# First-pass scores of batch row 0 from fp32 rows in four row groups, with a new order on every engine

## The chip, the cores and the metric

One Trainium2 chip, 8 cores. Each core gets two of the sixteen batch rows, called row 0 and row 1 here, and runs the same program on them; no core talks to another. The metric is the device time of the slowest core in microseconds (us).

Engines, as the profile names them: PE is TensorE's matmul, PEld its weight load, DVE is VectorE, ACT ScalarE, POOL GpSimd, SP SyncE, which here only issues DMAs. A name with a q (ACTq, SPq) is that engine's queue: a DMA issue, or a wait, that the engine's instructions stand behind.

## The reference, cut to what matters

Two blocks, each attention and then a feed-forward part, under a modulated layer norm. What the change touches is the first attention: 16 heads of 8 numbers, 256 tokens.

```
h = layernorm(x) * (1 + ca) + sa
q, k, v = split(h @ Wqkv + bqkv)                 # 16 heads, dh = 8
scores = (q @ k.T + q @ shifted(rel_emb).T) / sqrt(8)
out = softmax(scores) @ v;  x = x + ga * (out @ Wout + bout)
h = layernorm(x) * (1 + cb) + sb
x = x + gb * moe_top4_of_16(h)                   # router, gate/up, down
h = layernorm(x) * (1 + ca') + sa'
x = x + ga' * holographic_attention(h)           # cumsum over time, sin/cos rotors
h = layernorm(x) * (1 + cb') + sb'
x = x + gb' * channel_mix(h)
```

## The kernel before

Everything is kept transposed: features on the 128 partitions, the 256 tokens of a row along the free axis. Each engine runs one list of calls, written out by hand at the end of its block (DVE's at the end of the file); semaphores tie them together. `need(engine, name, b, k)` waits until a named step of row b has been done k times. An engine runs its list strictly in order, so a call that waits holds all behind it.

Row b goes through these steps. `stats`, `moments` (DVE), `deviation` (POOL's pow), `normal` (DVE) and `head_1` to `head_5` (PE, ACT) make the normed input and project it to q and k, in fp32, one head number per group of 16 partitions; `head_6` makes v. The head dimension is only 8. So q and k are split into three bf16 parts each: `part` (ACT) takes the leading part, `rest` (DVE for row 0, POOL for row 1) the rest of it, `part_2` (ACT) the second part, `rest_2` the third. DMAs then spread these parts into `rows_b`, where one head's products of all part pairs lie on 104 partitions, 32 of them for the maximum and a one-hot code of the heads. `spread(b)` on SP issues q's copies, 9 for row 0 and 18 (q and k) for row 1; `spread_keys(0, m)` on ACT issues the 9 of k of row 0.

The attention takes two passes. **First pass**: `scores(b, n)`, n = 0 to 7, four heads and half of the queries each, four bf16 products on 104 partitions into 1024 columns of PSUM; `maxima(b, n)` (DVE, L1704) takes each query's maximum. Row 0 alternates between the two halves of `ring`, row 1 has one bank (`side`). Then `split_max` (DVE), `turn_max` (PE), `copy_max` (ACT, L1186) and `rows_of_max` (DVE) put the negated maxima into `rows_b`. **Second pass**: `scores_t(b, n)` (PE) gives the scores turned and less the maximum, `exps(b, n)` (ACT, L1195) the exponentials, `values(b, n)` (PE, L697) the products with v, 32 columns of weights a head in four column groups. `copy_values`, `turn_values` (L707), `attn_norm`, `attn_out_1`, `attn_tail`, `attn_out_2` (L721), `attn_tail_2` and `residual1` end the attention. `warm(n, bank)` is n products whose result nobody reads.

ACT also makes the rotor angles (`angles`, L1127 to L1132), a table for the exponentials (`exp_set`) and the heads' one-hot code of each row (`heads_hot`, L1113). DVE reduces the angles in `angles(c, half)`, c = 1 to 3, `angles_clip` and `angles_abs`; ACT turns them into sines and cosines (`rotor_sines`, `rotor_cosines`). POOL's `inverse_columns` makes a column of 1/sqrt(t), which PE's `turn_inv` (L557) spreads. `memory_weights` (DVE, L1616, L1618) scales wo and wk.

The rest: the router (`route`, `route_2`, `turn_scores`, `broadcast`), the experts (`gate_up` L779, `gate_clip`, `bend`, `up_first`, POOL's `expert_pair` L425, `last_first`, `down_pair` L795, `experts_out` L1797), the memory attention (`phases`, `phase_values`, `memory_a` to `memory_s` on DVE, `memory_in` and `memory_out` on POOL, `memory_wo` L834, `memory_end` L1878) and the channel mix (`mix_in`, `mix_1` to `mix_3`, `mix_out`).

## Time and profile before

| | |
|---|---|
| median of 3 runs | 218.35 us (217.46 to 218.42) |
| the profiled execution | 218.45 us |
| span of its slowest core (core 3) | 216.7 us |
| spans of the eight cores | 210.6 to 216.7 us |
| busy PE, PEld | 175.7 us (81%), 136.1 us (63%) |
| busy DVE, ACT, POOL | 164.8 us (76%), 120.0 us (55%), 80.3 us (37%) |
| chain that ended last | PE 52%, DVE 28%, issue 9%, ACT 5%, POOL 4% |

The profile is one execution, of its slowest core. Times of instructions count from that core's first instruction. Busy PE is modelled from pipelined products. "granted clock" is the share of TensorE's full speed, 2.4 GHz, that was granted in a stretch; the other level is 1.2 GHz. A wait is put down to what released it.

### The profile page before, as it was taken

The page shows a single profiled execution, that of the slowest core. Times are in us where ns is not written, and L with a number is a line of the kernel's source. Part 1 is how long each engine was busy: PE and PEld are TensorE (multiplying, and loading weights), DVE is VectorE, ACT ScalarE, POOL GpSimd, SP SyncE. Part 2 cuts the span into 40 slices and gives each one's busy share as a digit, 9 for nine tenths or more (in the row PEclk, how much of TensorE's full clock was granted, in tenths as well). Part 3 has the DMA queues.
Part 4 walks back from the last instruction along what each step waited for, and adds up shares of the span by engine and source line. Part 5 has one row for each costly group of instructions (what it writes and reads, how often), then busy time and mean ns, then how long its engine had stood idle before and what let it go on. Part 6 is the DMA issues. An engine that isn't in the chain of part 4 may idle for free.

```text
span 216.7 us, 2857 instructions; the slowest of 8 cores (210.6 to 216.7 us)
## 1 busy us (share of the span) xinstructions
PE 175.7 (81%) x950; PEld 136.1 (63%) x950; DVE 164.8 (76%) x315; ACT 120.0 (55%) x190; POOL 80.3 (37%) x73
## 2 busy tenths in 40 slices
PE   0289685889889999989999896595399966999892
PEld 0269472746655468887687775474378745888681
DVE  7766539745763988768985399999999999999231
ACT  3712179859236979579879979574245206250031
POOL 8101050000020002764037741807659965776010
PEclk9999999669996999999999999679569997699999
DMA  4802523598700000000000000000000000000000
GB/s 75 217 10 77 143 64 99 129 294 253 254 4 3 0 0 0 3 0 2 0 3 0 0 2 0 2 0 0 0 5 0 0 0 0 3 0 0 0 24 24
DMA packets 11887, 9.14 MB, mean 42 GB/s; under 512 B 1201, under 2 KB 10850, under 8 KB 11874
## 3 DMA queue, kind: packets, MB, share of 16 engines
q1 hardware_dynamic: 9984, 8.27, 13.6%
q10 hardware_dynamic: 1890, 0.70, 1.6%
q8 instruction: 7, 0.11, 0.2%
q14 instruction: 6, 0.05, 0.1%
HBM read 6.35 MB, written 0.26 MB: 31 GB/s over the span
## 4 chain that ended last, share of the span: by engine, by line
PE 52%; DVE 28%; issue 9%; ACT 5%; POOL 4%; DVEq 0%; POOLq 0%; ACTq 0%
PE ring L779 8%; PE pb L834 7%; PE pa L795 5%; DVE smax L1704 4%; PE ring L684 3%; DVE prod L1829 2%; PE pb L697 2%; PE pa L697 2%; POOL gsc L425 2%; PE side L809 2%; PE ring L735 2%; PE side L527 2%; PE side L655 2%; DVE ring L1848 2%; DVE pa L1848 2%
## 5 line engine op out<-in xcount | busy, mean ns | idle before, releaser
L779 PE MATMUL ring<-ht,wgu 128*128 128x256 f32 x128 | 30.6, 384 | 1.4 <-ACT upc L1258 1.0
L779 PEld LDWEIGHTS ring<-ht,wgu 128*128 128x128 f32 x128 | 24.4, 196 | 5.1 <-ACT gsc L1245 1.9
L834 PE MATMUL pb<-prod,wo 128*128 128x256 f32 x80 | 22.4, 428 | 0.3 <-POOL prod L442 0.3
L425 POOL TENSOR_TENSOR gsc<-gsc,rows 128x512 f32<-128x512 f32 x8 | 12.8, 1608 | 18.8 <-ACT gsc L1251 18.7
L834 PEld LDWEIGHTS pb<-prod,wo 128*128 128x128 f32 x80 | 17.0, 217 | 3.9 <-POOL prod L442 0.7
L398 POOL TENSOR_TENSOR rstd<-veps,mhalf 128x2 f32<-128x2 f32 x8 | 6.7, 838 | 31.4 <-DVE veps L1657 20.1
L442 POOL TENSOR_TENSOR prod<-prod,rotors 128x512 f32<-128x512 f32 x12 | 15.5, 1299 | 6.2 <-DVE prod L1842 4.8
L425 POOL TENSOR_TENSOR gsc<-gsc,sc_all 128x512 f32<-128x512 f32 x8 | 10.0, 1273 | 20.8 <-ACT gsc L1251 20.8
L795 PE MATMUL pa<-upc,wdown 128*128 128x256 f32 x64 | 17.7, 417 | 0.0
L434 POOL TENSOR_TENSOR prod<-o_raw,rotors 128x512 f32<-128x512 f32 x12 | 16.6, 1398 | 2.3 <-PE pb L834 1.9
L1245 ACT ACTIVATE gsc<-ring,gub_t 128x256 f32<-128x256 f32 x32 | 13.4, 473 | 4.8 <-PE ring L779 2.5
L809 PE MATMUL side<-hb,wk 128*128 128x256 f32 x32 | 10.7, 465 | 5.8 <-DVE frac L1805 4.3
L1704 DVE TENSOR_REDUCE smax<-side 128x4 f32<-128x1024 f32 x8 | 9.8, 1222 | 6.8 <-PE side L655 6.8
L1195 ACT ACTIVATE prob<-ring 128x1024 f32<-128x1024 f32 x12 | 11.9, 1021 | 4.8 <-PE ring L684 4.7
L795 PEld LDWEIGHTS pa<-upc,wdown 128*128 128x128 f32 x64 | 13.0, 208 | 2.4 <-DVE upc L1784 0.3
L1829 DVE TENSOR_TENSOR_SCAN prod<-keep,prod 128x512 f32<-128x512 f32 x8 | 11.6, 1471 | 1.4 <-POOL prod L434 1.4
L417 POOL TENSOR_TENSOR x<-xt,ya 128x256 f32<-128x256 f32 x2 | 1.5, 726 | 30.0 <-ACT ya L1215 30.0
L1784 DVE SCALAR_TENSOR_TENSOR upc<-upc,gsc 128x512 f32<-128x512 f32 x12 | 9.9, 826 | 3.4 <-POOL gsc L425 3.4
L809 PEld LDWEIGHTS side<-hb,wk 128*128 128x128 f32 x32 | 6.9, 231 | 8.3 <-DVE frac L1805 5.6
L1251 ACT ACTIVATE gsc<-gsc,gate_top 128x512 f32<-128x512 f32 x16 | 11.6, 727 | 0.2
L1151 ACT ACTIVATE hb<-centb 128x256 f32<-128x256 f32 x4 | 1.7, 419 | 18.2 <-DVE centb L1652 18.2
L1704 DVE TENSOR_REDUCE smax<-ring 128x4 f32<-128x1024 f32 x8 | 9.2, 1217 | 3.3 <-PE ring L655 3.3
(318 smaller groups left out, 436.6 us busy)
## 6 DMA issues: line engine op xcount, KB each, us to landing
wgu<-_L_ffn_gate_up_proj_dram SPq DMA_DIRECT2D x1, 2048.0 KB, 11.7
rows<-qk_part SPq DMA_DIRECT2D x18, 64.0 KB
upc<-in_L_wmod_dram SPq DMA_DIRECT2D x2, 384.0 KB, 6.0
sc_all<-qk_part SPq DMA_DIRECT2D x9, 64.0 KB
sc_all<-qk_part ACTq DMA_DIRECT2D x9, 64.0 KB
wo<-in_L_attn_Wo_dram SPq DMA_DIRECT2D x1, 512.0 KB, 12.9
wk<-in_L_attn_Wk_dram SPq DMA_DIRECT2D x1, 512.0 KB, 6.8
wv<-in_L_attn_Wv_dram SPq DMA_DIRECT2D x1, 512.0 KB, 8.0
```

The source lines that it names most:

```text
L425: pool.tensor_tensor(gsc[:, n % NG, :], gsc[:, n % NG, :], sca, ALU.mult).then_inc(S["gsc"], 1)
L434: pool.tensor_tensor(prods[g][:, n - 1, :], val[:, h, :], t[:, 2 * c:2 * c + 2, :].rearrange("p k t -> p (k t)"), ALU.mult).then_inc(S["in ...
L442: pool.tensor_tensor(prods[g][:, n - 1, :], prods[g][:, n - 1, :], t[:, 2 * c:2 * c + 2, :].rearrange("p k t -> p (k t)"), ALU.mult).then_ ...
L779: last = mm(ring[:, n % 2, g * 512 + j * L:g * 512 + (j + 1) * L], lhsT=wgu[:, 2 * n + j, g:2 * D:2], rhs=ht[:, b, :], start=True, stop=Tr ...
L795: last = mm(pa[:, 0:L], lhsT=wdown[:, 2 * n + j, :], rhs=upc[:, n % NU, j * L:(j + 1) * L], start=False, stop=(n == 7 and j == 1), skip_gr ...
L809: last = mm(pb_k[:, j * L:(j + 1) * L], lhsT=wk[:, (2 * c + j) * P:(2 * c + j + 1) * P], rhs=hb[:, b, 1:L + 1], start=True, stop=True, ski ...
L834: last = mm(pb[:, 0:L], lhsT=wo[:, (n - 1) // 2, 2 * c + j, :], rhs=prods[(b * CC + c) % 3][:, n - 1, j * L:(j + 1) * L], start=(c == 0 an ...
L1195: af(prob[:, n % NPT, :, :].rearrange("p i q -> p (i q)"), probability_bank(b, n), ACT.Exp).then_inc(S["prob"], 1)
L1245: af(gsc[:, n % NG, j * L:(j + 1) * L], ring[:, n % 2, j * L:(j + 1) * L], ACT.Relu, scale=-1.0, bias=gub_t[:, 0, 2 * n + j:2 * n + j + 1] ...
L1251: af(gsc[:, n % NG, :], gsc[:, n % NG, :], ACT.Silu, scale=-ALPHA, bias=gate_top[:, 0:1]).then_inc(S["silu"], 1)
L1704: nc.vector.tensor_reduce(smax[:, n // 4, 4 * (n % 4):4 * (n % 4) + 4], spread_bank(b, n).rearrange("p (h k) -> p h k", h=4), AX_X, ALU.ma ...
L1829: nc.vector.tensor_tensor_scan(prods[g][:, n - 1, :], keep[:, :], prods[g][:, n - 1, :], 0.0, ALU.mult, ALU.add).then_inc(S["cu" + str(n)], 1)
```

## The change

**New data.** Row 0's first pass no longer reads the split bf16 rows. `spread_full` (SP, ahead of `spread(0)`) issues four DMAs that copy q and k of row 0 in fp32 into `full_rows`, which lies in the buffer of the rotors: head h goes to row group h mod 4, partitions 32(h mod 4) to +7. `scores_first(n)` multiplies over these 8 partitions in fp32, four heads a call from two row groups, the groups in turn; `maxima_first(n)` writes the maxima to their places. The second pass still reads the split rows, and so does all of row 1. `scores(0, n)` and `maxima(0, n)` are gone, and row 0's second pass now waits for `rows_z`.

```diff
+        full_rows = rotors[:, :, :, :].rearrange("p n k t -> p (n k) t")[:, 0:8, :].rearrange("p (s n) l -> p s n l", n=2)
+        def heads_of(u):
+            return [(r, 2 * (u // 2) + s) for r in (2 * (u % 2), 2 * (u % 2) + 1) for s in range(2)]
+            def spread_full():
+                need(sp, "q_sb", 0, 1)
+                need(sp, "k_sb", 0, 1)
+                for r in range(4):
+                    sp.dma_start(full_rows[32 * r:32 * r + DH, :, :, :].rearrange("p s n l -> p s (n l)"),
+                                 qk[r:P:4, 0, :, :].rearrange("p n l -> p (n l)")).then_inc(SET["full"], 16)
+            spread_full()
             spread(0)
             spread(1)
...
+            def scores_first(n):
+                if n == 0:
+                    pe.wait_ge(SET["full"], 16 * 4)
+                    pe.wait_ge(*upto("dve", "mod_01"))
+                    pe.wait_ge(*upto("dve", "cols"))
+                if n >= 2:
+                    need(pe, "s_max", 0, n - 1)
+                heads = heads_of(n % 4)
+                for j in (0, 2, 1, 3):
+                    r, s = heads[j]
+                    last = mm(spread_bank(0, n)[:, j * L:(j + 1) * L], lhsT=full_rows[32 * r:32 * r + DH, s, 0, (n // 4) * P:(n // 4 + 1) * P],
+                              rhs=full_rows[32 * r:32 * r + DH, s, 1, :], start=True, stop=True, skip_group_check=True)
+                last.then_inc(S["s_ps"], 1)
...
+            def maxima_first(n):
+                need(dve, "s_ps", 0, n + 1)
+                u = n % 4
+                top = smax[:, n // 4, :].rearrange("p (a c g r) -> p a g r c", a=2, c=2, g=2)
+                nc.vector.tensor_reduce(top[:, u // 2, u % 2, :, :],
+                                        spread_bank(0, n).rearrange("p (r c k) -> p r c k", r=2, c=2), AX_X, ALU.max).then_inc(S["s_max"], 1)
```

**New order.** All five lists are reordered from end to end, with the same calls otherwise. The new order of the places that the prediction speaks of, each engine's list cut to them ("..." is what lies between):

```
POOL  constants  inverse_columns  deviation(0,1)  deviation(1,1)  rest(1)  rest_2(1) ...
PE    head_1(0)  turn_conditions ... head_5(0)  head_6(0)  modulations x2  turn_bias
      head_1(1)  head_3(1)  head_5(1)  scores_first(0..2)  turn_ffn  turn_inv
      scores_first(3..7)  head_6(1)  warm(7)  turn_max(0)  warm(4)  scores_t(0,0) (0,1)
      warm(6)  values(0,0)  scores_t(0,2)  scores(1,0)  scores_t(0,3)  values(0,1)
      scores_t(0,4)  scores(1,1)  values(0,2) (0,3) ... values(0,7)  scores(1,4)
      turn_values(0)  scores(1,5)  warm(4)  attn_out_1(0)  scores(1,6)  attn_out_2(0)
      scores(1,7)  norm_mean(0,2) ... down_pair(0,7)  gate_up(1,1)  norm_mean(0,3)
      turn_scores(1) ... memory_wo(1,3,1)  mix_2(0)  memory_wo(1,3,2) ...
ACT   load_small  load_rest  head_1(0)  heads_hot(0)  head_2(0)  part(0)  spread_keys(0,0)
      part_2(0)  head_1(1)  head_2(1)  spread_keys(0,1)  part(1)  spread_keys(0,2)
      part_2(1)  angles  heads_hot(1)  copy_max(0)  exp_set  exps(0,0) ...
      bend(0,4)  rotor_sines ... bend(0,7)  rotor_cosines  route(1) ...
      copy_broadcast(1,3)  modulate(0,3)  bend(1,4)  value(0,0)  up(1,4)  phase(0,0) ...
DVE   ... head_5(0)  rest(0)  moments(1) ... modulations  head_5(1)  rest_2(0)
      maxima_first(0..5)  mix_weights  (6)  inverse_roots  (7)  split_max(0)  angles(1,0)
      rows_of_max(0)  angles(1,1)  head_6(1)  angles(2,0) (2,1)  maxima(1,0..4)
      attn_norm(0)  maxima(1,5..7) ... route(0)  angles(3,1)  route_2(0)  angles_clip x2
      angles_abs  memory_weights  attn_norm(1)  up_first(0,0) ...
      memory_a(0,0)  memory_c(0,0,1)  memory_a(0,1)  memory_c(0,0,2)  expert_last(1,4) ...
```

In before, the same places read: POOL ran `inverse_columns` between `rest(1)` and `rest_2(1)`. PE ran `head_1(1)` between the modulations and `head_6(0)` behind `turn_bias`; then head_3(1), head_5(1), turn_ffn, warm(7), turn_inv, scores(0,0), head_6(1), scores(0,1), warm(4), scores(0,2..7), warm(6), turn_max(0), scores(1,0), scores_t(0,0..2), scores(1,1), values(0,0), values(0,1); scores(1,5) stood ahead of turn_values(0), scores(1,6) ahead of attn_out_1(0) and scores(1,7) behind attn_out_2(0). ACT ran heads_hot(0) ahead of head_1(0), spread_keys(0,1) ahead of head_1(1), spread_keys(0,2) ahead of part(1), exp_set ahead of heads_hot(1). DVE ran all of `angles(c, half)` between scale(0,2) and angles_clip, maxima(1,5) ahead of attn_norm(0), and memory_weights ahead of experts_out(0).

## Rows read from the trace of the kernel before

**Rows 1.** Each core: us from first to last instruction, mean granted clock.

```profile
core 3: 216.7 us, clock 0.919
core 5: 210.6 us, clock 0.959
```

**Rows 2.** Core 3 by stage: length; busy PE, PEld, DVE, ACT, POOL; clock; DMA.

```profile
42.00:50.00 8.00, 6.92 (x56) 3.86 (x60) 3.87 (x5) 4.43 (x7) 0.00 (x0) 0.79 0.97 280
64.00:70.00 6.00, 5.36 (x41) 3.14 (x39) 2.02 (x5) 3.88 (x5) 0.70 (x1) 0.72 0.01 3
80.00:120.00 40.00, 38.44 (x189) 31.44 (x188) 30.12 (x81) 32.78 (x57) 18.26 (x15) 1.00 0.00 1
120.00:130.00 10.00, 8.99 (x41) 7.34 (x39) 7.50 (x8) 8.13 (x17) 5.79 (x4) 1.00 0.00 1
130.00:200.00 70.00, 55.57 (x215) 45.02 (x216) 68.99 (x90) 29.84 (x55) 44.35 (x34) 0.83 0.00 1
```

**Rows 3.** Timeline 16 to 31 us: start, length, instruction, count, idle before, releaser.

```profile
16.10 0.42 DVE L1690 TENSOR_TENSOR qk<-ring,relb 128x256 f32<-128x256 f32 x1
22.31 0.39 ACT L1163 ACTIVATE xt<-pb 128x256 f32<-128x256 f32 x1 [2.23 <-issue]
23.65 1.93 ACTq L1107 DMA_DIRECT2D sc_all<-qk_part  x3
24.25 2.08 PE L627 MATMUL pb<-hta,wqk 128*128 128x256 f32 x4 [0.74 <-ACT hta L1170]
26.76 0.41 DVE L1690 TENSOR_TENSOR qk<-pb,relb 128x256 f32<-128x256 f32 x1
27.98 1.16 POOL L405 TENSOR_TENSOR frac<-qk,qk_part 128x512 f32<-128x512 f32 x1 [9.44 <-ACT qk_part L1176]
29.83 0.71 PE L557 MATMUL pb<-ident,inv_c 128*128 128x128 f32 x4 [0.80 <-POOL inv_c L393]
```

**Rows 4.** Timeline of VectorE, 30 to 42 us.

```profile
31.02 8.01 DVE L1704 TENSOR_REDUCE smax<-ring 128x4 f32<-128x1024 f32 x7 [3.32 <-PE ring L655]
39.34 1.22 DVE L1704 TENSOR_REDUCE smax<-ring 128x4 f32<-128x1024 f32 x1
```

**Rows 5.** Timeline of ScalarE, 29 to 44 us.

```profile
29.70 3.30 ACT L1127 ACTIVATE prod<-xk,cols 128x256 f32<-128x256 f32 x8
...
37.09 1.28 ACT L1180 ACT_TABLE_LOAD   x1
...
38.50 3.60 ACT L1113 ACTIVATE rows<-slot_of 32x4096 bf16<-32x4096 bf16 x1
42.01 0.36 ACT L1186 ACTIVATE m_sb<-ring 32x256 bf16<-32x256 bf16 x1
43.55 1.02 ACT L1195 ACTIVATE prob<-ring 128x1024 f32<-128x1024 f32 x1 [1.18 <-PE ring L684]
```

**Rows 6.** TensorE's groups by shape: busy us, mean ns; last, its queue at 49.67.

```profile
L779 PE MATMUL ring<-ht,wgu 128*128 128x256 f32 x128 | 30.6, 384 | 1.4 <-ACT upc L1258 1.0 <-DVE upc L1777 0.4
...
L697 PE MATMUL pa<-prob,vt 128*32 128x256 f32 x64 | 5.1, 447 | 0.0
...
49.67 0.16 PEld L697 LDWEIGHTS pa<-prob,vt 128*32 128x32 f32 x8 [0.21 <-issue]
```

**Rows 7.** Timeline 55 to 61 us: turn_values, attn_out_2, last maximum of row 1.

```profile
55.85 1.10 PE L707 MATMUL ring<-ident,o_raw 128*128 128x128 f32 x8 [0.17 <-ACT o_raw L1202]
...
58.98 0.70 PE L721 MATMUL ring<-o_t,wout 128*128 128x256 f32 x2 [0.47 <-ACT o_t L1208]
...
60.25 1.23 DVE L1704 TENSOR_REDUCE smax<-side 128x4 f32<-128x1024 f32 x1 [0.70 <-PE side L655]
```

**Rows 8.** Timeline 106 to 122 us: memory_weights, expert_pair.

```profile
106.07 3.22 DVE L1616 TENSOR_SCALAR wo<-wo,cols 128x128 f32<-128x128 f32 x16
...
121.03 1.26 POOL L425 TENSOR_TENSOR gsc<-gsc,rows 128x512 f32<-128x512 f32 x1 [1.18 <-ACT gsc L1251]
```

**Rows 9.** Timeline near the end: memory_end of row 1.

```profile
202.30 0.48 DVE L1878 SCALAR_TENSOR_TENSOR dif<-pb,mods,inv_s 128x256 f32<-128x256 f32 x1 [1.93 <-PE pb L834]
```

More of the change, by code:

```diff
@@ L960, in _ @@
             down_bias(0)
+            values(1, 6)
             values(1, 7)
@@ L1064, in _ @@
             memory_wo(1, 3, 1)
+            mix_2(0)
             memory_wo(1, 3, 2)
@@ L1328, in _ @@
             part_2(0)
-            spread_keys(0, 1)
             head_1(1)
             head_2(1)
+            spread_keys(0, 1)
+            part(1)
             spread_keys(0, 2)
-            part(1)
             part_2(1)
             angles()
-            exp_set()
             heads_hot(1)
             copy_max(0)
+            exp_set()
             exps(0, 0)
@@ L1382, in _ @@
             bend(0, 4)
+            rotor_sines()
             gate_clip(0, 5)
```

418 lines of the change are left out of this document (206 added, 212 removed).

## The prediction

> **What bounds the kernel now.** I read the cores first, then the busy time by stage, then each stretch that the diff touches in order of time. The slowest core is core 3, at 216.7 us; the execution as a whole took 218.45, so 1.75 us lie around that span. Core 5 runs the same program in 210.6 us at a mean clock of 0.959 against 0.919 [rows 1]. So 6 us between cores hang on when TensorE's clock is down, and a new order moves those moments too. The stages of core 3 [rows 2] show three regimes. From 80 to 120 us TensorE is busy 38.44 of 40 us: it is the bound, with 1.56 us to win. From 130 to 200 VectorE is busy 68.99 of 70: it is the bound, and what counts is when this stage starts. Ahead of 80 us no engine is full and the order of a chain decides. There, in 42 to 50 and 64 to 70, core 3 has a granted clock of 0.79 and 0.72, that is, parts of these stretches at 1.2 GHz instead of 2.4.
>
> The chain that the change attacks is row 0's first pass. q and k of row 0 are there at 16.52 (16.10 plus 0.42), yet the first product of scores follows turn_inv, which starts at 29.83 [rows 3]. turn_inv waited for inv_c of POOL, queued behind rest(1), which runs from 27.98 to 29.14 [rows 3]. The eight maxima then run at VectorE's pace: seven take 8.01 us, 1.14 each, and the last ends at 40.56 [rows 4]. ScalarE is just as late: from 29.70 (angles) it has work without a gap until heads_hot(1) ends at 42.10, and copy_max(0) starts at 42.01 [rows 5]. So two chains arrive at copy_max(0) together, and the first exponential is at 43.55 [rows 5]. Taking one of them away is worth little if the other stays.
>
> **The change, part by part.** *The copies.* spread_full puts four more issues at the head of SP's queue, at about 16.6. An issue of the nearest kind takes 1.93/3 = 0.64 us on ScalarE's queue [rows 3], so 2.6 us, and the data should be there by 22, long before use. It costs something to those behind it on SP: spread(0), the 18 issues of spread(1) and the weights after them. Now spread(1) is also held by the third part of row 0, whose rest_2(0) is moved behind head_5(1) on VectorE. I get 27.1 for that part, three issues for it, then 18 issues: the end of spread(1) comes at about 40.7, some 1 us later than by the same count for before (part 0 of row 1 ready at 27.9, 18 issues of 0.65). scores(1, 0) is moved behind the third scores_t, at about 44.7 by my count, which hides that; if it didn't, 1 us would be lost.
>
> *Row 1's head.* TensorE now does head_6(0), all modulations, turn_bias and head_1(1) ahead of head_3(1). That is the same work as before, and it ended at 21.5 there; ScalarE used to copy xt only at 22.31 because it was issuing DMAs (2.23 us of "issue" ahead of it) [rows 3], and spread_keys(0, 1) is now behind it. So head_5(1) starts at 23.5 instead of 24.25: -0.75. q and k of row 1 then stand at 26.4 instead of 27.17 [rows 3].
>
> *The first pass.* It can start behind head_5(1), at 25.4 instead of 30.38. A set is four heads, eight instructions in fp32. Ends of its price: values() puts fp32 products on four column groups and takes 5.1 us for 64 instructions, 80 ns each; plain fp32 products take 30.6 for 128, 239 ns each [rows 6]. No row shows row groups. With two of them at work I take twice the price of four, 160 ns, 1.3 us a set; without overlap it is 1.9. At the start the clock is at its lower level: head_5's four instructions take 2.08 us, 520 ns each [rows 3], over twice the price of the same shape later [rows 6], so the first one or two sets take 2.1 us each (4.2 without overlap). With overlap: 25.4 + 2 x 2.1 + 6 x 1.3 = 37.4, one maximum behind it 38.6, mpart and its transpose 39.5. That is 1.8 us ahead of before (41.3), not 5.
>
> The Trainium skill (TensorEngine Tiling (Array Packing), Key Properties) says that different tiles work in parallel, but that a change of tiling mode drains the engine, which speaks against mixing turn_ffn, turn_inv and head_6 into these sets. The trace agrees on the second: 0.21 us of issue stand ahead of a 32-column product after a whole-array one [rows 6], here four times, and VectorE's pace covers them.
>
> *ScalarE's chain.* This is where the gain stops. part(1) moves by -0.8 with q and k. spread_keys(0, 2) waits for part 2 of row 0 (27.1) and then issues for 1.93 us [rows 3], to 29.1; part_2(1) stands behind it and ends at 29.7. So angles starts at 29.7 as before. Between 29.70 and 42.10 lie angles, exp_set (table load and one instruction, 37.09 to 38.50) and heads_hot(1); the change only takes exp_set out from ahead of copy_max(0), which then starts at 40.7. The table load behind it ends at 42.4, as the maxima's rows and the first scores_t do. **First exponential: 42.5, -1.05.** Cost of the first pass itself on the path: none, as long as it ends before 40.7; margin 1.2 us.
>
> *Row 0's second pass with row 1's maxima.* values(0, 0) comes right behind two scores_t, which is good: before, one ScalarE wait of 2.3 us stood there. Against it, VectorE does angles(1, 1) to (2, 1) (three of 1.22 us) ahead of maxima(1, 0), and row 1 has one bank, so scores(1, 1) waits in TensorE's queue with row 0's values behind it. I set these two at 0 together, between -1.7 (half of a low-clock stretch saved) and +1.7. One step is clearly late: scores(1, 4) to (1, 7) each stand one place later. In before, attn_out_2 starts 3.13 us after turn_values and the last maximum 4.4 after it [rows 7]. Now attn_norm(0) goes ahead of maxima(1, 5), and after it come three rounds of product and maximum (0.6 + 1.2 us) of which two were there: +1.2, less 0.2 that the norm used to wait. **+1.0.**
>
> *80 to 120 us.* rotor_sines and rotor_cosines, one ScalarE instruction each, move from behind the routing of row 1 into row 0's experts, turn_scores(1) goes behind row 0's last product, memory_weights (16 + 1 instructions, from 106.07, with experts_out(0) held behind it) moves to about 74, where VectorE waits [rows 8]. What they free is bounded by TensorE's idle time, 1.56 [rows 2]. **-1.2** (0 to -1.6). Covers: at 74 to 82 memory_weights with angles_abs delays attn_norm(1) by a microsecond or so, and gate_up(0, 2) waits for up_first; if TensorE isn't behind by then it costs up to 1.5.
>
> *Start of VectorE's stage.* It comes from POOL: expert_pair at 121.03, then memory_in [rows 8]. With ScalarE relieved and value(0, 0) and both memory_c pulled forward: **-0.7** (between 0 and -2.5, VectorE's idle time in 120 to 130 [rows 2]). Inside 130 to 200 the same VectorE work is only permuted: 0 (+-0.5).
>
> *The end.* mix_2(0) goes ahead of the last memory_wo, and mix_out(0) on VectorE stands ahead of memory_end(1), which started right as the last product was done, 202.30 [rows 9]. Its two instructions no longer fit: **+0.3**.
>
> Sum: -1.05 + 0 + 1.0 - 1.2 - 0.7 + 0.3 = -1.65, from 218.45: **216.8 us**. The median of the three runs is 218.35, 0.1 lower, so no correction.
>
> **Rivals.** (a) *Row groups don't overlap.* 25.4 + 4.2 + 7 x 1.9 + 0.9 for the two transposes = 43.8; last maximum 45.0; 3.0 from there to the first exponential, as before: 48.0, 4.5 later than before. With 0.2 us less per set (idle time between sets is in my price) it is 3.5. That gives 218.45 + 3.5 - 0.6 = 221.4. It decides once a set takes over 1.5 us. For: no row of this trace shows it. Against: column groups do overlap. The Trainium skill (TensorE: Matmul & The Clock Gate, Part 3: Packing small matmuls) states that row groups run together; by it this rival falls away.
> (b) *Row 1's maxima become the chain*, slower. The single bank makes each round wait for VectorE, which now has angles before and attn_norm between them; from 44 to 61 us TensorE stands in order behind scores(1, n). If the three angles are not covered that is +1.7, with the +1.0 that I have, and 0.7 for memory_weights at 74: 218.45 - 1.05 + 2.7 + 0.7 - 0.7 = 220.1. It decides where maxima(1, 0) starts later than the fifth scores_t ends. For: VectorE's free time there is short.
> (c) *All cancels.* The win at 43 us is used up by 80, and 80 to 120 stays full: 218.2.
> (d) *The clock moves in our favour.* Core 5 has no low stretch in 42 to 50 and 64 to 70. Core 3's two come to 0.21 x 8 and 0.28 x 6 us of missing clock [rows 2], 3.4 us, of which I count 2.3 as on the path: 214.5. For: core 5 shows that the same program can run without them. Against: TensorE would idle from 39 to 41.6 by my count, and core 3's clock fell around such waits before; core 3 is the slowest, and any of eight can be.
>
> **How the numbers follow.** Forecast 0.42, (a) 0.12, (b) 0.20, (c) 0.13, (d) 0.13. The unknown prices around the forecast are about +-1.7. The range leaves out the far ends of (a) and (d): 214.0 to 221.0. A change under 0.5% (1.1 us) can't be told from none here. Faster by more than that: (d), and 0.3 of the forecast's 0.42: 0.43. Slower: (a), (b) but for 0.04, some 0.02 of the rest: 0.30. Within: 0.27.
>
> **What would show it.** Right: a set of scores_first about 1.3 us long with two row groups overlapped; copy_max(0) at 40.7 directly behind heads_hot(1); the first exponential at 42.5; the last maximum of row 1 relative to turn_values later by 1; memory_a(0, 0) near 120 to 121. Wrong: VectorE waiting for scores_first at each set, copy_max(0) waiting for its transpose, or a step in 44 to 61 where TensorE is idle behind a maximum of row 1. The forecast falls as a whole if the granted clock of the slowest core moves by more than 0.01 of the span.

## The result, and the profile after

The changed kernel takes **223.6 us** (median of four runs, 222.36 to 223.66) against 218.4 for the kernel before: a ratio of 1.0228, with a 95% interval of 1.0131 to 1.0325. The forecast was 216.8, the range 214 to 221. The profiled execution took 223.64, the span of its slowest core, core 6, is 221.8. In some executions the cores of one die run some per cent longer at a lower granted clock; these are left out of every ratio below.

The cores of the changed kernel (us from first to last instruction, mean granted clock), which answer to [rows 1]:

```profile
core 3: 217.4 us, clock 0.956
core 6: 221.8 us, clock 0.934
```

The mean clock is higher than before and the kernel slower. The column misleads: it stands at 1.00 until a core's first record, which here comes at 45.9 us. Core 4 has records from 16.4 us on, and they show the lower level through the whole first pass:

```profile
25.00:40.80 15.80, 13.00 (x73) 8.44 (x66) 9.99 (x12) 11.84 (x13) 2.31 (x2) 0.50 0.46 123
```

The sets of core 6 take the same time as its own (2.07 us against 2.08), so the clock was as low there. The stages of core 6 (columns as in [rows 2]):

```profile
27.00:45.95 18.95, 16.15 (x84) 11.36 (x76) 11.95 (x15) 11.52 (x14) 2.31 (x2) 1.00 0.49 131
69.60:79.90 10.30, 9.84 (x58) 4.78 (x59) 6.30 (x23) 6.37 (x9) 0.40 (x1) 0.51 0.00 0
80.00:120.00 40.00, 39.62 (x232) 32.35 (x231) 27.82 (x73) 34.20 (x58) 14.31 (x13) 1.00 0.00 1
130.00:200.00 70.00, 54.38 (x214) 42.42 (x213) 68.48 (x87) 33.66 (x63) 40.35 (x33) 0.88 0.00 1
```

The second row is new: 10.3 us at the lower clock in row 1's second pass. TensorE is full from 80 to 120 as before, VectorE from 130 to 200.

The start, from the timeline of core 6 (answers to [rows 3]):

```profile
16.59 3.02 SPq L343 DMA_DIRECT2D rotors<-qk  x4
...
23.46 2.08 PE L641 MATMUL pb<-hta,wqk 128*128 128x256 f32 x4 [0.74 <-ACT hta L1196]
...
25.47 2.10 PE L680 MATMUL ring<-rotors 8*128 8x256 f32 x16
28.87 2.07 PE L680 MATMUL ring<-rotors 8*128 8x256 f32 x8 [1.30 <-DVE smax L1738]
...
32.56 2.10 PE L680 MATMUL ring<-rotors 8*128 8x256 f32 x16
35.97 3.21 PE L680 MATMUL ring<-rotors 8*128 8x256 f32 x16 [1.30 <-DVE smax L1738]
39.37 2.08 PE L680 MATMUL ring<-rotors 8*128 8x256 f32 x8 [0.20 <-DVE smax L1738]
```

Copies, row 1's head and the first set stand where the forecast put them. But what follows does not speed up. A set of eight instructions takes 2.07 us by itself to the end of the pass. Two sets that follow each other without a wait lie on different pairs of row groups and take 2.10 us together; the next set then waits 1.30 us for the first of their maxima. From the costliest groups of the page (busy us, mean ns, idle before):

```profile
L680 PE MATMUL ring<-rotors 8*128 8x256 f32 x64 | 11.6, 669 | 2.8 <-DVE smax L1738 2.8
L1738 DVE TENSOR_REDUCE smax<-ring 128x4 f32<-128x1024 f32 x8 | 9.6, 1222 | 5.3 <-PE ring L680 5.3
```

Before, VectorE set the pace, with seven maxima in 8.01 us [rows 4]. Now it waits 5.3 us for the products. From the first to the last maximum it takes 13.9 us on every core, 8.3 to 8.4 before, and the last one comes 2.2 us later than at 39.34, though the first is 3.4 us earlier. The timelines of VectorE and ScalarE on core 6, which answer to [rows 4] and [rows 5]:

```profile
41.49 1.23 DVE L1738 TENSOR_REDUCE smax<-ring 128x4 f32<-128x1024 f32 x1 [0.19 <-PE ring L680]
```

```profile
37.11 3.60 ACT L1139 ACTIVATE rows<-slot_of 32x4096 bf16<-32x4096 bf16 x1
45.95 0.37 ACT L1212 ACTIVATE m_sb<-ring 32x256 bf16<-32x256 bf16 x1 [5.24 <-PE ring L690]
46.34 1.28 ACT L1206 ACT_TABLE_LOAD   x1
...
47.74 1.92 ACT L1221 ACTIVATE prob<-ring 128x1024 f32<-128x1024 f32 x2
```

ScalarE was free at 40.7, as forecast, and then waited 5.24 us. The transposed maxima (L690) stand behind v of row 1 and seven warming products, which at the lower clock take 3.2 us themselves: the maxima were split at 43.16, and their transpose started at 45.52. The table load now lies between copy_max(0) and the first exponential. That comes at 47.74 instead of 43.55; of these 4.2 us, 2.2 lie ahead of the last maximum and 2.0 behind it.

Later, on core 6 (answers to [rows 7], then [rows 8]):

```profile
59.35 1.09 PE L733 MATMUL ring<-ident,o_raw 128*128 128x128 f32 x8 [0.17 <-ACT o_raw L1228]
...
63.00 0.60 PE L747 MATMUL ring<-o_t,wout 128*128 128x256 f32 x2
...
65.13 1.22 DVE L1730 TENSOR_REDUCE smax<-side 128x4 f32<-128x1024 f32 x1 [0.70 <-PE side L665]
```

```profile
82.11 3.22 DVE L1642 TENSOR_SCALAR wo<-wo,cols 128x128 f32<-128x128 f32 x16
```

Row 1's last maximum stands 5.8 us behind turn_values, 4.4 before. Where the span went, from starts in the timelines; "quiet" is the pair of cores without a low clock between 58 and 73 us:

| from, to | core 3 before | core 6 after | core 4 before (quiet) | core 3 after (quiet) |
|---|---|---|---|---|
| start to first exponential | 43.5 | 47.7 | 43.5 | 47.3 |
| to row 1's first exponential | 20.6 | 21.4 | 19.1 | 21.4 |
| to row 0's first gate_up | 15.0 | 17.6 | 13.4 | 13.6 |
| to memory_end(0) | 97.2 | 95.3 | 95.7 | 95.3 |
| to the end | 40.2 | 39.8 | 39.6 | 39.8 |
| span | 216.7 | 221.8 | 211.2 | 217.4 |

The 5.1 us between the slowest cores are +4.2 +0.8 +2.6 -1.9 -0.5, to rounding. Core 3 of before had low stretches of its own, so the quiet pair, which has none, is the fairer one: +3.9 +2.3 +0.2 -0.4 +0.2, 6.1 us to rounding. So two questions: why is the first pass slow, and where does the loss between 47 and 87 us come from?

### The profile page after: what moved, and what is told of

Same layout as the page of the kernel before. It is cut to its first block, busy times and chain, and to the rows that moved or that the text cites. A ratio compares the mean times of both kernels' runs of the same rounds, so it can differ in the third digit from the quotient of the medians.

```text
span 221.8 us, 2927 instructions; the slowest of 8 cores (216.3 to 221.8 us)
## 1 busy us (share of the span) xinstructions
PE 183.9 (83%) x982; PEld 139.6 (63%) x982; DVE 166.3 (75%) x315; ACT 119.1 (54%) x190; POOL 78.0 (35%) x73
## 4 chain that ended last, share of the span: by engine, by line
PE 55%; DVE 23%; issue 9%; POOL 8%; ACT 3%; DVEq 0%; POOLq 0%; ACTq 0%
PE ring L805 12%; PE pb L860 6%; PE ring L680 5%; PE pa L821 4%; POOL prod L448 3%; PE pb L723 3%; DVE prod L1863 2%; POOL prod L456 2%; DVE smax L1730 2%; PE ring L710 2%; PE side L541 2%; DVE smax L1738 2%; DVE prod L1624 2%; DVE slot_of L1518 2%; PE pa L723 1%
## 5 line engine op out<-in xcount | busy, mean ns | idle before, releaser
L412 POOL TENSOR_TENSOR rstd<-veps,mhalf 128x2 f32<-128x2 f32 x8 | 6.3, 790 | 46.3 <-DVE veps L1683 34.8
L860 PE MATMUL pb<-prod,wo 128*128 128x256 f32 x80 | 20.2, 399 | 1.6 <-DVE prod L1907 1.4
L860 PEld LDWEIGHTS pb<-prod,wo 128*128 128x128 f32 x80 | 15.6, 201 | 5.7 <-issue 2.1
L821 PE MATMUL pa<-upc,wdown 128*128 128x256 f32 x64 | 16.3, 397 | 0.5 <-DVE upc L1825 0.5
L448 POOL TENSOR_TENSOR prod<-o_raw,rotors 128x512 f32<-128x512 f32 x12 | 15.1, 1273 | 3.3 <-PE pb L860 2.4
L439 POOL TENSOR_TENSOR gsc<-gsc,rows 128x512 f32<-128x512 f32 x8 | 11.9, 1486 | 11.3 <-ACT gsc L1277 11.3
L1818 DVE SCALAR_TENSOR_TENSOR upc<-upc,gsc 128x512 f32<-128x512 f32 x12 | 12.2, 1026 | 4.7 <-POOL gsc L439 4.6
L1221 ACT ACTIVATE prob<-ring 128x1024 f32<-128x1024 f32 x12 | 11.9, 1021 | 4.2 <-PE ring L710 4.0
L680 PE MATMUL ring<-rotors 8*128 8x256 f32 x64 | 11.6, 669 | 2.8 <-DVE smax L1738 2.8
L1811 DVE TENSOR_SCALAR upc<-ring,up_b 128x256 f32<-128x256 f32 x24 | 10.4, 476 | 3.6 <-PE ring L805 3.6
L1863 DVE TENSOR_TENSOR_SCAN prod<-keep,prod 128x512 f32<-128x512 f32 x8 | 11.6, 1456 | 0.0
## 6 DMA issues: line engine op xcount, KB each, us to landing
wo<-in_L_attn_Wo_dram SPq DMA_DIRECT2D x1, 512.0 KB, 13.4
```

The lines of the kernel that those rows point to most:

```text
L439: pool.tensor_tensor(gsc[:, n % NG, :], gsc[:, n % NG, :], sca, ALU.mult).then_inc(S["gsc"], 1)
L448: pool.tensor_tensor(prods[g][:, n - 1, :], val[:, h, :], t[:, 2 * c:2 * c + 2, :].rearrange("p k t -> p (k t)"), ALU.mult).then_inc(S["in ...
L680: last = mm(spread_bank(0, n)[:, j * L:(j + 1) * L], lhsT=full_rows[32 * r:32 * r + DH, s, 0, (n // 4) * P:(n // 4 + 1) * P], rhs=full_row ...
L821: last = mm(pa[:, 0:L], lhsT=wdown[:, 2 * n + j, :], rhs=upc[:, n % NU, j * L:(j + 1) * L], start=False, stop=(n == 7 and j == 1), skip_gr ...
L860: last = mm(pb[:, 0:L], lhsT=wo[:, (n - 1) // 2, 2 * c + j, :], rhs=prods[(b * CC + c) % 3][:, n - 1, j * L:(j + 1) * L], start=(c == 0 an ...
L1818: stt(out=upc[:, n % NU, :], in0=upc[:, n % NU, :], scalar=1.0 - LIMIT, in1=gsc[:, n % NG, :], op0=ALU.max, op1=ALU.mult).then_inc(S["act" ...
```

## The experiments

Each group of kernels ran on one chip beside the kernel before. That one took 218.5 us with e1 to e8, but 223.1 to 223.3 with e9 to e18. The records of those runs show grants of 0.81, most of them from around 190 us on, that are in no profile of the others. That the kernel before met them too is likely, but no profile of it was kept there. So ratios are read inside a group, never across.

**e1 and e2: each half alone.**

```diff
e1: the change, with the split rows in the first pass
-            spread_full()
-            scores_first(n) / maxima_first(n)
+            scores(0, n) / maxima(0, n)
e2: the kernel before, with the fp32 rows
+            spread_full()
-            scores(0, n) / maxima(0, n)
+            scores_first(n) / maxima_first(n)
```

> The changed kernel with the fp32 first pass undone: spread_full, scores_first and maxima_first are gone, scores(0, n) and maxima(0, n) of the kernel before stand at their places in the new order. Theory A (the loss lies in the fp32 first pass, whose products on 8 partitions run at TensorE's lower clock): the first exponential comes at about 45 us, since the rows of row 0 now land late (rest_2(0) stands behind head_5(1)), and the total is 219 to 220. Theory B (the new order costs the time, above all the maxima of row 1 one place later): 222 or more, near the changed kernel's 223.6.

> The kernel before, in its own order, with only the fp32 first pass put in (four copies ahead of the split rows, scores_first and maxima_first at the places of scores(0, n) and maxima(0, n)). Here seven 128-partition products (warm) stand ahead of the first set, as before. Theory A: the clock rises at 28 us and falls again during the first pass, some sets take 2.1 us instead of 1.1, the first exponential comes at 45 to 48, and the total is 220 to 224. Theory B: the first pass is covered by VectorE's maxima (1.14 us each), the first exponential stays at 43.5 to 44.5 and the total at 218 to 219.

Measured: e1 1.0273 (1.0229 to 1.0316), e2 1.0216 (1.0175 to 1.0258). Each half alone loses as much as both; e1 is theory B by its time, e2 theory A. In e1 the first maximum starts at 31.1 to 33.3 (rest_2(0), which makes the last split rows, now stands behind head_5(1)), and the first exponential at 46.3 to 48.6. TensorE waits there for the copies of the split rows, on core 3 thus:

```profile
31.63 1.89 PE L668 MATMUL ring<-sc_all 104*128 104x256 bf16 x8 [6.08 <-DMA sc_all<-qk_part]
```

So the low clock is not the fp32 rows' doing alone. The new order has no warming products ahead of the first pass, and with the bf16 products over 104 partitions the clock comes up within it (at 38.1 to 38.7) on four cores, and only at 44.0 to 46.8 on the other four. In e2 the warming products stand ahead of the sets, the clock does rise, and on core 2 it shows both prices of a set in one pass. From the timeline of TensorE there:

```profile
30.35 1.13 PE L684 MATMUL ring<-rotors 8*128 8x256 f32 x8
32.06 1.13 PE L684 MATMUL ring<-rotors 8*128 8x256 f32 x8
34.21 1.44 PE L684 MATMUL ring<-rotors 8*128 8x256 f32 x16
36.67 5.85 PE L684 MATMUL ring<-rotors 8*128 8x256 f32 x32 [1.02 <-DVE smax L1742]
```

A set of eight instructions takes 1.13 us at the upper level. Two ran in 1.44 us where they followed each other, so the four row groups overlap. At 38.6 the clock falls, within the last row, whose four sets take 5.85 us, and it stays down until 45.4. The first exponential is at 47.3 to 50.5.

**e3 and e4: warming ahead of the first set.** The seven warming products of `warm(7)`, in e4 seven fp32 products over 8 partitions instead.

```diff
+            pe.wait_ge(*upto("dve", "mod_rest"))
+            warm(7, pb_k)         # e4: 7 x mm(pb_k, full_rows[0:DH, ...], full_rows[0:DH, ...])
             scores_first(0)
...
-            warm(7, pb_k)
             turn_max(0)
```

> The changed kernel with its warm(7) moved from behind head_6(1) to ahead of scores_first(0), that is seven fp32 products of 128 partitions by 128 columns directly behind head_5(1). Theory A1 (products on 8 partitions neither raise nor hold the clock): it rises at about 28 us and falls back within the first pass, sets go back to 2.1 us, first exponential 45.5 to 47, total 221.5 to 223.5. Theory A2 (it is TensorE's waits for the maxima that keep the clock down; once up, it makes sets short and stays up): sets of 1.2 us after 28, first exponential 42.5 to 43.5, total 219 to 220.

> As the run before, but the seven extra products read 8 partitions (of the fp32 rows) instead of 128: same number, same columns, same place. Theory A1: the clock doesn't rise before 44 us, all sets take 2.1 us, first exponential 48 or later, total 223.5 to 225. Theory A2: no difference to the run before.

Measured: e3 1.0286 (1.0254 to 1.0318), e4 1.0363 (1.033 to 1.0396). Core 1 of e3, by stretch:

```profile
26.50:29.90 3.40, 2.23 (x26) 1.70 (x25) 1.73 (x3) 0.63 (x1) 1.15 (x1) 1.00 0.22 56
29.90:47.70 17.80, 15.55 (x75) 10.89 (x76) 12.98 (x17) 13.21 (x16) 1.15 (x1) 0.50 0.51 138
```

Theory A1 holds in both by its mechanism; both times are 1 us or more above its ranges. On all eight cores of e3 the clock rises at 26.5 to 29.3 and is down again 3.4 us later, in the middle of the first sets, though TensorE stays busy 15.55 of the next 17.8 us. In e4 no core's clock rises behind the products over 8 partitions; it does at 49.7 to 52.2, after the next warming products over 128. The order of the kernel before can be compared too: e2 held the clock for 10.2 us on six cores and 3.4 on two, the kernel before for 6.8 to 13.7 us, and there it was back 3.4 to 6.8 us later, in e2 only 6.8 to 17.1 us later.

**e5: two more 128-partition products behind every set.**

```diff
             scores_first(0)
+            warm(2, pb_k)
             scores_first(1)
+            warm(2, pb_k)
...
```

> The changed kernel with warm(7) ahead of its first set and two more 128-partition warming products behind each of the eight sets. Theory A (the products over 8 partitions neither raise nor hold TensorE's clock; the products over 128 partitions do): the granted clock is back at 1.0 before 30 us and stays there until the last set; a set takes 1.1 to 1.3 us (2.07 in the changed kernel), the last maximum of row 0 starts by 39.5 us (41.5), the first exponential at 42.5 to 43.5 us (47.7), and the kernel takes 219 us, about 4.5 us under the changed one. Theory B (a set takes 2.1 us whatever the clock, for the four row groups don't run together there): the last maximum still starts after 42 us with the clock up, and the time is 224 us or more. Theory C (the start isn't what costs; row 1's later places and a low stretch at 70 to 80 us are): the first exponential comes at 43 us and the time is still over 222 us.

Measured: 1.0561 (1.0492 to 1.063); theory A fell in that form. On seven cores the clock fell after 3.4 us just the same, and each round of set and warming then takes 3.2 us: with products between them, two sets no longer run side by side. Core 4 held it for 10.2 us:

```profile
35.09 1.13 PE L680 MATMUL ring<-rotors 8*128 8x256 f32 x8
36.15 0.82 PE L761 MATMUL side<-ident 128*128 128x128 f32 x4
36.90 2.08 PE L680 MATMUL ring<-rotors 8*128 8x256 f32 x8
38.90 1.22 PE L761 MATMUL side<-ident 128*128 128x128 f32 x4
```

The same set behind the same products takes 1.13 us ahead of the fall at 36.6 and 2.08 behind it. That settles the price: it is the clock's, not the row groups'.

**e6 and e7: 32 partitions in each row group.** 24 of them hold zeros, so the scores are the same; e7 has warm(7) ahead as in e3.

```diff
-                    ... lhsT=full_rows[32 * r:32 * r + DH, s, 0, ...], rhs=full_rows[32 * r:32 * r + DH, s, 1, :]
+                    ... lhsT=full_rows[32 * r:32 * r + 32, s, 0, ...], rhs=full_rows[32 * r:32 * r + 32, s, 1, :]
```

> The changed kernel, its first pass over 32 partitions in each row group, 24 of which hold zeros (so the same scores, from products that fill all 128 rows of the array). Theory A, form 1 (it is the 8 partitions a row group that leave the clock low): the clock rises during the first pass, before 38 us, the later sets take about 1.1 us and the first exponential comes at 43 to 45 us; 220 to 221 us. Form 2 (it is the kind of product, fp32 in row groups, whatever its partitions): the clock stays low until the warming products behind the last set, as in the changed kernel: the first exponential at 47.7 us, 223.6 us.

> As the kernel with 32 partitions in each row group, with warm(7) moved ahead of the first set. Form 1 of theory A: the clock, raised by warm(7) before 30 us, is held through the first pass: every set about 1.1 us, the first exponential at 42.5 to 43.5 us, 219 us. Form 2: it falls within some 4 us of the first set, as with 8 partitions behind warm(7): the first exponential at 46 to 48 us, 224 to 225 us.

Measured: e6 1.0305 (1.0261 to 1.0349), e7 1.0334 (1.028 to 1.0388). Both ratios hold a cost that is not the first pass's: the zeros are written by GpSimd ahead of row 0's `deviation`, 1.79 us, and head_5(1) starts at 25.2 instead of 23.5 on most cores. In e6 the clock rises in the pass on one core of eight, for 3.4 us. In e7 it is held for 10.2 us on four cores (1, 3, 6, 7), on one of them thus:

```profile
29.30:39.50 10.20, 7.85 (x72) 5.43 (x73) 7.56 (x8) 8.38 (x12) 2.04 (x2) 1.00 0.41 112
39.50:46.30 6.80, 6.16 (x29) 4.50 (x26) 6.73 (x12) 5.09 (x5) 0.00 (x0) 0.50 0.48 114
```

On the others it goes up and down in turns. So the two forms of the theory were too sharp: the partitions at work do count (the same sequence, 1.7 us earlier, held it for 3.4 us on every core of e3), but 32 a group don't secure it either. These runs show what the clock costs the pass. VectorE on core 1:

```profile
30.97 3.69 DVE L1741 TENSOR_REDUCE smax<-ring 128x4 f32<-128x1024 f32 x3 [2.15 <-PE ring L682]
...
41.01 1.22 DVE L1741 TENSOR_REDUCE smax<-ring 128x4 f32<-128x1024 f32 x1
```

From the first to the last maximum it is 10.0 to 10.3 us on the four cores that held the clock, 11.9 on the four that did not, 13.9 in the changed kernel. Cores 1, 6 and 7 of e7 have spans of 216.1 to 216.5, about the shortest of the changed kernel's profile (216.3); core 4 with 223.9 sets the time.

**e8: the start without the fp32 rows.** What else the change does at the start, put into the kernel before.

```diff
 POOL
             constants()
+            inverse_columns()
             deviation(0, "1")
...
 PE
-            turn_inv()
             scores(0, 0)
...
             scores(0, 3)
+            turn_inv()
 ACT
-            exp_set()
             heads_hot(1)
             copy_max(0)
+            exp_set()
```

> The kernel before with three places mended and no fp32 rows: GpSimd's inverse_columns first, turn_inv behind scores(0, 3), and the exponential's table load behind copy_max(0). Every product of the first pass keeps its 128 partitions. Theory A (the loss is the clock's and the copies' alone, the rest of the start's gain is free to have): the granted clock is up before 30 us, the last maximum starts at 39 us, the first exponential at 42.2 to 42.8 us (43.55 before), and the time is 217.2 to 218 us. Rival (the start's gain is lost again behind row 0's second pass): the first exponential is earlier by 1 us and the time is 218.3 us.

Measured: 0.995 (0.99 to 0.9999), 217.44 us, theory A. The last maximum starts at 37.7 to 38.8 (39.3 before) and the first exponential at 42.5 to 43.7, so up to 1 us of the forecast's start can be had with the products of before. ScalarE's chain of the forecast is borne out by it, on core 5:

```profile
37.03 3.60 ACT L1113 ACTIVATE rows<-slot_of 32x4096 bf16<-32x4096 bf16 x1
40.54 0.36 ACT L1186 ACTIVATE m_sb<-ring 32x256 bf16<-32x256 bf16 x1
40.91 1.28 ACT L1180 ACT_TABLE_LOAD   x1
...
43.37 1.94 ACT L1195 ACTIVATE prob<-ring 128x1024 f32<-128x1024 f32 x2 [0.96 <-PE ring L684]
```

**e9: the order behind the start, alone.**

```diff
 PE from gate_up(0, 0), ACT from gate_clip(0, 0), POOL from expert_pair(0, 0): as in the change
 DVE
             angles_abs()
+            memory_weights()
             up_first(0, 1)        # from here as in the change
```

> The kernel before, with the change's new order only from the experts' stage on: PE from gate_up(0, 0), ScalarE from gate_clip(0, 0), VectorE from up_first(0, 1) with memory_weights ahead of it, GpSimd from expert_pair(0, 0). Up to there it is the kernel before, so the start (first exponential at 43.5 us) and its clock stay. Theory A, from the two traces (on cores without a low stretch, gate_up(0, 0) to the end of the span is 135.1 us in the changed kernel's core 3 and 135.3 us in the core 4 of before): within 0.4 us of the kernel before, 218.0 to 218.5 us; row 0's eight pairs of gate_up take 19.7 us instead of 21.5, and the stretch behind them 1.2 us more. Rival (the step of 80 to 120 us was right and only drowned): 217.2 us or less, the gain of 1.2 us or more still there at memory_end(0).

Measured: 1.0282 (1.0228 to 1.0335), neither theory. Row 0's eight pairs take 28 to 29 us instead of 21.5, for my cut put memory_weights between up_first(0, 0) and up_first(0, 1). VectorE on core 3:

```profile
80.87 5.74 DVE L1616 TENSOR_SCALAR wo<-wo,cols 128x128 f32<-128x128 f32 x16
86.54 0.68 DVE L1618 TENSOR_SCALAR wk<-wk 128x1024 f32<-128x1024 f32 x1
87.14 1.65 DVE L1777 TENSOR_SCALAR upc<-ring,up_b 128x256 f32<-128x256 f32 x4
```

TensorE waited 6.2 us for up_first, its clock was then at the lower level for 6.8 us on every core, and ScalarE sat idle for 8.25 us up to 91.94. In the changed kernel the same calls lie in VectorE's idle time ahead of attn_norm(1), because four of six halves of the angles were done earlier. This early place is free only together with that. It is the cover that the forecast named ("costs up to 1.5"); without it the price was some 7 us. (e11, the same order on the start of e8, takes 28 to 30 us for the same pairs. Its ratio, 1.0622, is not used: four of its eight cores have a grant of 0.81 for 49 to 54 us from 99 us on.)

**e10: row 1's later places, alone.**

```diff
 PE   (every scores(1, n), n < 7, one place later in row 0's second pass)
-            scores(1, 0)
             scores_t(0, 0)
             scores_t(0, 1)
+            values(0, 0)
             scores_t(0, 2)
+            scores(1, 0)
...
 DVE
-            maxima(1, 5)
             attn_norm(0)
+            maxima(1, 5)
```

> The kernel before, with one thing of the change: row 1's sets of scores stand one place later in row 0's second pass on PE, and maxima(1, 5) stands behind attn_norm(0) on VectorE, as in the changed kernel. Theory A (these places cost what the two traces show between turn_values(0) and row 1's last maximum, 5.8 us against 4.4): that stretch is 5.8 us here too, row 1's first exponential comes 1.0 to 2.4 us later than in the kernel before, and the time is 219.5 to 221 us. Rival (the later places are hidden, and the longer stretch is the late start's doing): turn_values(0) to the last maximum stays at 4.4 us, and the time is 218.5 us.

Measured: 1.0131 (1.008 to 1.0182), theory A. turn_values to the last maximum is 5.8 us on all eight cores, 4.4 before. Three cores show what no core of before has:

```profile
66.90:77.20 10.30, 9.66 (x60) 5.35 (x60) 5.14 (x21) 6.17 (x9) 0.67 (x1) 0.50 0.01 2
```

There row 1's first exponential to row 0's gate_up takes 17.7 us; on the others 13.4.

**e12, e15, e16, e17: the places put back in the changed kernel.** e12 and e17 are the same kernel, e15 is the changed one again, e16 is it without warm(6); e15 to e17 ran on one chip.

```diff
 e12, e17, PE
             warm(4, pb_k)
+            scores(1, 0)
             scores_t(0, 0)
             scores_t(0, 1)
-            warm(6, pb_k)
-            values(0, 0)
             scores_t(0, 2)
-            scores(1, 0)
+            scores(1, 1)
+            values(0, 0)
...          (each later scores(1, n) one place earlier)
 e12, e17, DVE
             split_max(0)
+            head_6(1)
             angles(1, 0)
             rows_of_max(0)
-            angles(1, 1)
-            head_6(1)
-            angles(2, 0)
-            angles(2, 1)
             maxima(1, 0)
+            angles(1, 1)
             maxima(1, 1)
+            angles(2, 0)
             maxima(1, 2)
+            angles(2, 1)
...
+            maxima(1, 5)
             attn_norm(0)
-            maxima(1, 5)
```

> The changed kernel with row 1's sets of scores back at the places of the kernel before (scores(1, 0) right behind turn_max(0) and its warm(4), each later set one place earlier), maxima(1, 5) ahead of attn_norm(0), three of the four halves of the angles between row 1's first maxima instead of ahead of them, and without warm(6) moved out of the way of scores_t(0, 2). Theory A (the later places cost 1.4 us themselves and, with TensorE's clock low from about 70 to 80 us on some cores, 4 us more on those): turn_values(0) to row 1's last maximum is back at 4.4 us (5.8 in the changed kernel), no core has a stretch of 10 us at the low clock between 60 and 85 us, and the time is 3 to 4 us below the changed kernel's, a ratio of 1.005 to 1.01 to the kernel before. Rival (the places don't matter to the slowest core, the late start and its clock are all): a ratio of 1.02 or more.

> The changed kernel once more, unaltered, so that it stands beside the next two on one chip. Theory A and the rival alike: a ratio of 1.015 to 1.03 to the kernel before. If it is under 1.01 here, the ratio of 1.023 was that of one chip, and what the row-1 places were said to cost has to be measured against this one.

> The changed kernel without the six warming products that stand ahead of row 0's first values. Theory A (the later places of row 1 cost, warm(6) little): the first exponential of row 0 to turn_values(0) takes 11.0 us instead of 11.6, the rest as in the changed kernel, with stretches of 10 us at the low clock between 60 and 85 us on some cores; 0.6 us less than the changed kernel. Rival (warm(6) is what keeps row 1 late): 3 us or more less, and no such stretch.

> The kernel with row 1's places back once more, beside the changed kernel on one chip. Theory A: 3 us or more below the changed kernel, a ratio of 0.99 to 1.0 to the kernel before, no stretch of 10 us at the low clock between 60 and 85 us on any core. Rival (the gain was the chip's, not the kernel's): within 1 us of the changed kernel.

Measured: e12 0.9931 (0.9906 to 0.9955). On the other chip, e15 223.94 us (223.14 to 225.98), e17 221.51 (221.34 to 222.04), 2.4 us less. e16 took 223.6 to 226.5, no gain: warm(6) is not it. No ratio to the kernel before is given there. The low clock in row 1's second pass, counted over the records of all cores (0.5 beginning between 58 and 73 us):

| kernel | cores with 6.8 us or more | longest |
|---|---|---|
| before | 0 of 8 | 3.4 |
| changed (first profile, e15) | 5 of 16 | 10.2 |
| e16, changed without warm(6) | 3 of 8 | 10.2 |
| e10, later places in the kernel before | 3 of 8 | 10.2 |
| e2, fp32 rows in the order of before | 1 of 8 | 10.2 |
| e12 and e17, places back | 0 of 16 | 0 |
| e13 and e18 (below), places back, start of before | 3 of 16 | 6.8 |
| all ten profiles with the later places | 25 of 80 | 10.2 |
| all ten with the places of before | 4 of 80 | 10.2 |

With the places back the clock, once up, stays up from 47 to 136 us on all 16 cores, though the first exponential is as late as in the changed kernel (46.6 to 48.4). TensorE's stretch on core 6 of e12:

```profile
45.95:80.00 34.05, 30.79 (x296) 19.56 (x297) 27.25 (x53) 24.28 (x33) 1.42 (x2) 1.00 0.40 123
```

So theory A holds in its mechanism and not in its times. turn_values to the last maximum is back at 4.4 us and no core has the stretch, but the gain is 2.4 us where 3 to 4 were expected. The stretch costs the core that draws it 4 us (17.6 against 13.6 in the table of the result). The places' own 1.4 us are nearly gone by the end: on cores with neither the stretch nor a grant of 0.81 the spans are 216.9 and 217.0 in e17, 216.3 to 217.9 in the changed kernel. The later places make the stretch more frequent, and they are not the only way into it, as e2, e13 and e18 show; e5 has them and no such stretch.

**e13, e14, e18: the order behind the start, on a good start.** e12's lists from row 0's second pass on, behind the start of the kernel before (e13, e18), or behind e8's start (e14). `inverse_roots` and `angles(1, 0)` stand behind split_max(0).

> The start of the kernel before (no fp32 rows, up to turn_max(0)) with all the order that stands behind it in the kernel with row 1's places back: so the change without its first pass and without its later places of row 1, memory_weights in VectorE's idle time ahead of gate_up(0, 1). Theory A (the order behind the start is worth what the two traces show from row 0's first gate_up to the end, 0.2 to 2 us less than before): first exponential at 43.5 us, row 0's eight pairs 19.7 us (21.5 before), the stretch behind them 1.2 us longer, a ratio of 0.995 to 1.0. Rival (the gain of the experts' stage is given back wholly, or more, at any place): a ratio of 1.005 or more.

> As the kernel with the start of before, but with the mended start (inverse_columns first on GpSimd, turn_inv behind scores(0, 3), the exponential's table load behind copy_max(0)). Theory A (the parts add up): the first exponential at 42.5 to 43.7 us and a ratio of 0.99 to 0.995 to the kernel before. Rival (an earlier start is lost at the next stretch of low clock): no core's span is shorter than with the start of before, a ratio of 1.0.

> The kernel with the start of before and the order of the change behind it, once more, beside the kernel before. Theory A (the order behind the start is worth something wherever it runs; on an undisturbed chip what the traces show, 0.4 to 2 us): a ratio of 0.99 to 0.998 where the kernel before takes 218 us. Rival (the 1.4% of e13 came from grants of 0.81 near 190 us that the kernel before met on that chip and this one met later): a ratio of 1.0 or more where the kernel before takes 218 us, and again 0.986 where it takes 223 us.

Measured: e13 0.9858 (0.9816 to 0.9899), e18 0.9857 (0.9819 to 0.9894), e14 0.9863 (0.9835 to 0.9891). e13 and e14 lie below the ranges of both their theories; e18's is what its rival gave for a chip where the kernel before takes 223 us. Beside that kernel there, the order behind the start is no loss. The better start of e14 adds nothing to it (219.94 us against 220.31), which is the rival's case. The pairs of row 0 on core 2 of e13:

```profile
61.70:68.50 6.80, 6.80 (x36) 5.00 (x34) 2.86 (x8) 3.00 (x5) 0.71 (x1) 0.50 0.00 0
80.10:99.80 19.70, 19.70 (x100) 17.63 (x98) 14.29 (x30) 15.47 (x29) 9.60 (x8) 1.00 0.00 1
188.00:205.00 17.00, 17.00 (x73) 14.72 (x72) 12.30 (x18) 1.07 (x3) 8.71 (x8) 0.84 0.00 1
```

19.7 us as in the changed kernel, 21.5 before, with 1.5 us given back up to memory_a(0, 0). The last row has the grants of 0.81. All three ran where the kernel before took 223 us, and the profile of that one is from a chip where it took 218. e18's question, whether the ratio is the order's or comes of those grants, was therefore not answered, and it stays open how much of the 1.4% is left on a chip without them; the first two profiles show 0.5 to 1.9 us less from gate_up(0, 0) to memory_end(0). e13 against e12, both in one group, gives the price of the changed start on the slowest core: 220.31 against 221.55 us, 1.2 us. By the median of the eight spans it is 3.5 us (215.05 against 218.55); e13's slowest core, 218.7, is one with 6.8 us of low clock from 61.7 on and another low stretch at 44.7, and gives part of it back.

## Why the prediction was wrong

Point by point, as the prediction has it.

- *The copies*: right. Four issues took 3.02 us (2.6 forecast) and nobody waited for them on core 6.
- *Row 1's head*: right, 23.46 (23.5).
- *The first pass*: **this step failed**, in "2 x 2.1 + 6 x 1.3". I let two sets go at the lower clock and six at the upper, taking it that the clock would come up as it did before. It stayed down on every core: the warming products had moved behind the pass (e1), and over these sets it does not stay up even where they stand ahead (e3). The eight sets took from 25.47 to 41.45, 16.0 us instead of 12.0. Term by term on core 6: the first two 2.1 us together, not 4.2, as all four row groups worked; the other six 9.5 us, not 7.8; 2.8 us of waiting for VectorE and 1.6 us of turn_ffn and turn_inv between them, which the sum had at nothing. A set at the upper level is 1.13 us, not 1.3. With 8 x 2.1 the sum would have ended at 42.2, past the 40.7 that its margin reached to; that this is close to 41.45 is luck. The case was in reach: the rows for the lower level were head_5's own, and what would bring the clock back was not asked.
- *ScalarE's chain*: right up to its last link: heads_hot(1) ended at 40.71 (40.7). But then a wait of 5.24 us took the place of the one removed. Behind the last product stood also v of row 1 and warm(7), 4.1 us at this clock, which my count of "mpart and its transpose 39.5" left out. At the upper level they are 2.2 us (core 1 of e1), and TensorE then still waited 0.94 us for the maxima: they would have been hidden. First exponential 47.74, not 42.5: 5.2 of the 6.8 us between forecast and measurement.
- *Row 0's second pass*: 11.6 us; 12.3 on core 3 before and 10.7 on its quiet cores: inside +-1.7. *Row 1's places*: +1.4 (+1.0 forecast), the mechanism right. Left out was that the clock then stays down for 7 to 10 us on some cores: +4 on those that draw 10. e12 and e17 and the count over twenty profiles show that it goes with the places; why it does, these runs leave open.
- *80 to 120 us*: right in direction. The pairs of row 0 take 1.8 us less (-1.2 forecast), and no core lost anything through memory_weights.
- *Start of VectorE's stage*: wrong: gate_up(1, 0) to memory_a(0, 0) takes 22.5 us instead of 21.0, +1.5 for the -0.7. Both steps together are -0.3, not -1.9.
- *The end*: +0.3 was not seen: from row 1's memory_end to the end 14.3 us (14.4).
- *The sign of being wrong*: the prediction said that it falls if the slowest core's granted clock moves by more than 0.01. It moved, from 0.919 to 0.934, but upwards, by the column's reading alone.

Of the rivals, (a) came nearest in time (221.4), but not in mechanism: two sets in 2.10 us and the two in 1.44 of e2 show the row groups at work together, as the Trainium skill states (TensorE: Matmul & The Clock Gate, Part 3: Packing small matmuls). The drain at a change of mode, of which the Trainium skill speaks (TensorEngine Tiling (Array Packing), Key Properties), is not to be seen: all 2.8 us of idle time ahead of the sets are put down to VectorE. Nor do the 0.21 us of [rows 6] show it, as the prediction had it: TensorE's products run on without idle time there, and the idle time is its weight loads'. (b) had row 1's maxima right at 1.4 of its 2.7 us. (c), that all cancels, would have been 218.2. (d) had the right question, where the low stretches fall, and the wrong sign.

## What to carry to other kernels

Products packed onto few partitions saved a wait here, and ran at the lower clock throughout. Before a wait is traded for such products, ask what lifts the clock there and what holds it, and price them at the lower level too; warming products ahead of them were not enough (e3, e5). A loss of 1 us in an order that several cores run may cost 4 more on the one that draws a long stretch of low clock; count the stretches over all cores, not on the profiled one. And a call moved into idle time belongs to the move that made the idle time; taken alone it may land in the path (e9).

## What the runs showed of the hardware that was not expected

- How long the granted clock stayed up went with the partitions at work. In one sequence (e3, e7) it stayed for 3.4 us over sets of 8 partitions a row group and for 3.4 to 10.2 us over 32 a group; in another (e2, the kernel before) for 3.4 to 10.2 us over 8 and for 6.8 to 13.7 over the 104 of the bf16 rows, where type and number of the products differ too. Where a boundary lies, these runs do not tell.
- The mean clock of a core counts the time ahead of its first record as 1.00; the changed kernel reads 0.934 on its slowest core and its sets from 25 to 41 us ran at the lower level.
- memory_weights' sixteen instructions take 3.22 us by themselves and 5.74 on all eight cores of e9, where two of GpSimd's expert_pair and its residual1 run beside them.
- Grants of 0.81 appear in e9 to e18, most of them near 190 us, for which the order has no explanation. Cores 2, 3 and 6 of e15 have one and span 220.1 to 220.5 us; cores 1 and 4, otherwise alike, have none and span 217.4 and 217.9.
